# Two of four batches of a layer norm moved from ScalarE to VectorE, at the end of both attentions

### What does this kernel compute?

```python
# block L1 (L2 has the same order, with its own weights and an exact gelu)
ctx = jnp.einsum('bhqk,bhkd->bhqd', probs, v)
ctx = ctx.transpose(0, 2, 1, 3).reshape(B, S, D)
x = x + (ctx @ Wo + bo)
h = _ln(x) * g2 + beta2            # _ln: (x - mean) / sqrt(var + eps)
ff = _gelu2(h @ W1 + b1) @ W2 + b2
return x + ff
```

### What was edited?

Of group 0's four batches, VectorE now norms the first two, between the copy of the last batch's context products (`copy_ctx(B - 1)`) and that batch's reciprocal and context; ScalarE norms the last two. VectorE's wait for its own means moves up with it. TensorE's `turn(0)` waits for both signals, `p_first` and the new `p_half`.

```diff
@@ TensorE, feed_forward
                 def turn(g):
                     n = NG * l + g + 1
-                    pe.wait_ge(*((p_first, 2 + l + 1) if g == 0 else (m_n, n - 1 - l)))
+                    if g:
+                        pe.wait_ge(m_n, n - 1 - l)
+                    else:
+                        pe.wait_ge(p_first, 2 + l + 1)
+                        pe.wait_ge(p_half, l + 1)
@@ ScalarE
-            def normed_here(dst, src, g):
-
-                for j in range(GB):
+            def normed_here(dst, src, g, first=0):
+
+                for j in range(first, GB):
                     b = GB * g + j
                     ins = af(dst[:, g % 2, j, :], src[:, b, :], ACT.Identity, bias=NMR[:, b:b + 1], scale=NY[:, b:b + 1])
                 ins.then_inc(p_first, 1)
@@ ScalarE, end of attention
                 act.wait_ge(p_mean, 2 + l)
-                normed_here(cS, V if l else X, 0)
+                normed_here(cS, V if l else X, 0, 2)
@@ VectorE
-            def normed(dst, src, g, done):
-                for j in range(GB):
+            def normed(dst, src, g, done, last=GB):
+                for j in range(last):
                     b = GB * g + j
                     ins = v.tensor_scalar(dst[:, g % 2, j, :], src[:, b, :], NY[:, b:b + 1], NMR[:, b:b + 1], ALU.mult, ALU.add)
                 ins.then_inc(done, 1)
@@ VectorE, end of attention
                 mean_of(3 + 2 * l, 0, to_act=True)
                 copy_ctx(B - 1)
+                dve.wait_ge(p_mean, 2 + l)
+                normed(cS, x1, 0, p_half, 2)
                 row_sums(B - 1)
                 context(B - 1)
-                dve.wait_ge(p_mean, 2 + l)
                 normed(cS, x1, 1, m_n)
```

More of the change, by code:

```diff
@@ L241, in build @@
             "normed", "transposed", "xT_ready", "x_back", "x_natural", "qk_ready", "q_evacuated", "k_evacuated", "v_product", "v_ready"))
-        p_mean, p_first = sem("means_for_act"), sem("normed_by_act")
+        p_mean, p_first, p_half = sem("means_for_act"), sem("normed_by_act"), sem("normed_half")
         km_zero, bo_sum = sem("k_copies_zeroed"), sem("bo_plus_bv_wo")
```

### What does the profiler show before the change?

How to read it: one execution, slowest core, us unless ns; L and a number is a source line. 1 busy time by engine, 2 the same in 40 slices (tenths; PEclk the granted TensorE clock), 3 DMA queues, 4 the chain that set the end, 5 groups by cost and what they waited for, 6 DMA issues and landing times.

```text
span 330.0 us, 8893 instructions
## 1 busy us (share of the span) xinstructions
PE 298.5 (90%) x2985; PEld 208.0 (63%) x2985; DVE 235.1 (71%) x1484; ACT 244.0 (74%) x501; POOL 189.0 (57%) x236
## 2 busy tenths in 40 slices
PE   3998897799999999979999967999999999799995
PEld 2785455566566666847786554656666668476784
DVE  6585865878787787764286656988988867666265
ACT  6838748798999998965454467999999989654722
POOL 7870038888898989133120097989889880641000
PEclk9999999999999999999999979999999999999999
DMA  6999429999999800000000300000000000000012
GB/s 190 258 225 230 115 79 239 229 232 211 233 226 214 204 2 3 2 0 0 2 0 25 89 17 2 3 1 3 3 2 3 1 2 3 0 2 0 0 47 84
DMA packets 45037, 26.25 MB, mean 80 GB/s; under 512 B 2368, under 2 KB 43840, under 8 KB 44992
## 3 DMA queue, kind: packets, MB, share of 16 engines
q1 hardware_dynamic: 44704, 25.35, 35.6%
q10 hardware_dynamic: 288, 0.33, 0.3%
HBM read 20.95 MB, written 1.05 MB: 67 GB/s over the span
## 4 chain that ended last, share of the span: by engine, by line
PE 45%; POOL 22%; DVE 19%; ACT 6%; issue 5%; DMA 2%; SPq 0%; DVEq 0%; POOLq 0%; ACTq 0%
POOL WORK L386 16%; DVE WORK L1341 8%; PE P L763 8%; PE P L746 8%; PE P L603 6%; PE P L624 6%; PE P L649 3%; PE P L529 2%; DMA WORK<-in_x 2%; PE P L613 2%; DVE ST L1159 2%; PE P L710 1%; PE P L634 1%; DVE WORK L1229 1%; DVE V L1461 1%
## 5 line engine op out<-in xcount | busy, mean ns | idle before, releaser
L386 POOL TENSOR_TENSOR WORK<-WORK,MX 128x1024 f32<-128x1024 f32 x64 | 120.1, 1897 | 48.8 <-DVE MX L1341 48.3
L624 PEld LDWEIGHTS P<-CST,WORK 128*128 128x128 f32 x512 | 57.0, 142 | 25.7 <-issue 22.7
L624 PE MATMUL P<-CST,WORK 128*128 128x128 f32 x512 | 68.6, 277 | 3.9 <-ACT WORK L1018 2.7
L1341 DVE CUSTOM_DVE_ANT_0 WORK<-P,FS 128x128 f32<-128x128 f32 x256 | 56.5, 286 | 18.2 <-PE P L603 18.2
L1018 ACT ACTIVATE WORK<-WORK 128x1024 f32<-128x1024 f32 x64 | 67.5, 1055 | 1.1 <-POOL WORK L386 1.0
L1341 DVE CUSTOM_DVE_ANT_0 WORK<-P,CST 128x128 f32<-128x128 f32 x256 | 56.5, 286 | 14.0 <-PE P L603 14.0
L649 PE MATMUL P<-WORK,VP 128*32 128x128 f32 x1024 | 41.2, 279 | 2.8 <-DVE gcm L1324 2.8
L1341 DVE DVE_READ_ACCUMULATOR2_ANT MX<- 128x1 f32 x512 | 42.6, 83 | 0.0
L603 PE MATMUL P<-KM,QF 32*128 32x512 f32 x256 | 36.5, 640 | 1.6 <-DVE MX L1341 1.5
L1027 ACT ACTIVATE WORK<-P 128x512 f32<-128x512 f32 x64 | 34.7, 594 | 2.5 <-PE P L624 1.7
L1030 ACT ACTIVATE WORK<-P 128x1024 f32<-128x1024 f32 x32 | 32.3, 1008 | 3.2 <-PE P L624 3.2
(11 more groups left out here) (179 smaller groups left out, 541.3 us busy)
## 6 DMA issues: line engine op xcount, KB each, us to landing
FS<-in_fside_Bx16xSxS SPq DMA_DIRECT2D x64, 256.0 KB, 6.4
WORK<-in_x SPq DMA_DIRECT2D x4, 256.0 KB, 3.5
KM<-WORK SPq DMA_DIRECT2D x16, 64.0 KB, 1.9
WF<-in_w_ff SPq DMA_DIRECT2D x2, 512.0 KB, 7.1
KM<-FS SPq DMA_DIRECT2D x16, 64.0 KB, 1.9
out<-WORK SPq DMA_DIRECT2D x3, 256.0 KB, 2.3
WA<-in_w_attn SPq DMA_DIRECT2D x1, 512.0 KB, 5.9
V<-MSK SPq DMA_DIRECT2D x2, 256.0 KB, 6.7
```

The lines of the kernel that those rows point to most:

```text
L386: pool.tensor_tensor(SE[:, c, :, :], SE[:, c, :, :], MX[:, c, :, None].to_broadcast([128, HU, S]), ALU.subtract).then_inc(a_sub, 1)
L624: ins = tr(P[:, 4 + half, S * j:S * j + S], SE[:, v % 4, HQ * half + j, :], ident)
L1341: ins = v.tensor_tensor_reduce(SE[:, c, hh, :], ps[:, j, :], bias, 1.0, -3.0e38, ALU.add, ALU.max, accum_out=MX[:, c, hh:hh + 1])
```

### How long did it take before?

| | before |
|---|---|
| time, median of 3 runs | 333.19 us (332.38 to 334.11) |
| time of the profiled execution | 331.82 us |
| span of the profiled execution | 330.0 us |
| TensorE matmul busy | 298.5 us (90%) |
| ScalarE busy | 244.0 us (74%) |
| VectorE busy | 235.1 us (71%) |
| GpSimd busy | 189.0 us (57%) |

### What was expected?

The chain of waits was taken to run through TensorE's first feed-forward transposes, waiting for group 0's layer norm. Twice 0.75 us gave 1.5 us, from 333.2 to 331.7 us, range 330.5 to 333.2.

### Faster or slower?

The changed kernel takes 328.81 us (median, 328.72 to 330.19) where the kernel before takes 333.20 us (332.38 to 334.11).

The account below looks back on a forecast made before the run.

Parts of the forecast that it names:

- ScalarE's half of the norm: At the handover, ScalarE norms two batches instead of four behind its table load and ends 0.8 us sooner.
- VectorE's half is free: Before the last context, VectorE's two batches cost about 0.55 us, fall in 0.53 us of idle time, end before ScalarE's.
- The rival in which they delay the attention's last context: VectorE's batches delay the last context's reciprocal by 0.55 us per attention: 1.1 us more, 334.3 us; no own chance given.
- What is won should reach the end: After each handover, later work moves up with the transposes by about 0.75 us, and the kernel's end gains twice that.
- Nothing that runs on a clock of its own crosses the handover: At each handover, nothing independently timed holds the gain back; no time was put on this.

### Why was the prediction wrong: the wait was sized right, the clock behind it was left out?

The change acts at the handover, where an attention ends and its feed-forward begins: TensorE pauses there until the first group's layer norm is ready.

**ScalarE's half of the norm: right.** It was forecast to end about 0.8 us sooner, still starting right behind its table load. The four batches took 1.65 us and two take 0.88 us; TensorE's wait went from 1.43 to 0.66 us in the first attention and from 1.38 to 0.62 us in the second.

**VectorE's half is free: right.** Its two batches were put at 0.55 us in an idle stretch of 0.53 us. They take 0.59 us, and the reciprocal after them comes 0.02 us later than before, counted from the start of ScalarE's table load. The rival in which they delay the attention's last context and the kernel takes 334.3 us didn't come about.

**"What is won should reach the end", 0.75 us at each of two handovers: nearly right.** With the clock at 0.996 and over, the fastest execution before took 330.11 us and the fastest after 328.72 us, 1.39 us less. Twice 0.77 is 1.54; of this, the traces show 0.19 us given back in the second feed-forward (see the last section).

**"Nothing that runs on a clock of its own crosses the handover": this step failed.** TensorE's own clock does, and the forecast put its part at nothing. The main cause of the measured outcome beyond the forecast is that the pause at the handover often made TensorE fall to 1.2 GHz for the next 3.4 us, in the middle of dense matmuls, and that the shorter pause no longer does so. The number that shows it: with nine extra transposes, whose results nothing reads, put into each old pause on TensorE, and nothing moved or shortened, the kernel took 330.38 us instead of 332.41 (ratio 0.994, 0.992 to 0.996), although TensorE did more work and ScalarE's norm took its 1.65 us as before. In a second trace of the unchanged kernel, the granted clock is 0.50 from 144.0 to 147.4 us and from 283.9 to 287.3 us, right behind both handovers, and these two stretches cost about 1.3 and 1.5 us. Over the eight traces, an unfilled pause of 1.4 us was followed by half clock at 3 of 6 handovers; a pause of 0.66 us or less, or a filled one, at none of 10.

The sum then reads: about 1.4 us from the waits and 2.0 us from the clock at the handovers, which the filling measured by itself. That is 3.4 us, where the two comparisons gave 4.4 us (333.20 against 328.81) and 4.0 us (332.96 against 328.93). No run shows where the remaining 1.0 and 0.6 us come from. Chance has a part in it: the unchanged kernel had medians of 333.20, 332.41 and 332.96 us in three sets of runs, and the filling was held against the lowest of these. The number of slow stretches differs from execution to execution.

What misled: the page of the kernel before gave a mean clock of 0.993 and one slow slice at 192 us, and this looked like something far from the change. Its profiled execution (331.82 us) was also faster than the median (333.19 us) by 1.4 us, which is one such stretch. A sum on this one trace had nothing in it about the handovers' clock, as it happened to keep full clock at both.

The Trainium skill, "TensorE: Matmul & The Clock Gate", in its part on the HAM clock gate, says that activity releases the throttle, that this gate has only two levels, and that the monitor runs free and isn't reset when a kernel starts. The traces agree on the levels: the granted clock is 1.00 or 0.50 apart from the slices in which it changes. They fit the rest: TensorE was busy for the same 1.64 of 3.50 us before the first handover in two executions of the same kernel, of which one then ran at 0.50 and the other at 1.00.

Left open: why the clock still falls near 60, 192 or 202 us in some executions, also after the change; and spreads that the mean clock doesn't explain. The kernel before with its pauses filled took 330.19 and 331.55 us, both at 0.995; the changed kernel with its pause filled took 328.63 us at 0.997 and 329.50 us at 0.999. All eight executions of the unchanged kernel at 0.994 or 0.995 took 332.15 to 332.83 us, 2.0 us and more above its fastest. By an estimate from the mean clock (0.5 to 0.6% of 330 us lost, twice that at half clock) they have room for one stretch of 3.4 us only, and none in the traces cost over 1.5 us. No trace shows one of the eight.

### What carries over to other kernels?

A wait in front of dense matmuls on TensorE, like the 1.4 us here, can have two prices: its own length, and the chance that the clock is at half speed just behind it. Here the second was the larger: shortening the two waits gave about 1.4 us, filling them 2.0. Before a small gain is summed up from one trace, hold the mean clock and time of the profiled execution against the others: where the median is clearly above the profiled one (here by 1.4 us) and its clock is lower, stretches at half clock may be missing from the trace, and the pauses are the places to look. Where a pause can't be shortened, extra transposes into unused columns that end before the awaited data comes are worth a try: here they gave 2.0 us with no other change.

### What did the runs show of the hardware that was not expected?

More work on TensorE made the kernel faster: 18 additional transposes (nine in each of two pauses) brought it from 332.41 to 330.38 us. A pause of 1.43 us, among other short ones, was enough for the clock to fall in some executions and not in others. Each stretch at half clock that began while TensorE worked lasted 3.4 us, and the four that could be priced from traces cost between 0.95 and 1.5 us; no run shows why the cost differs.

Moving one stream of work up made it meet another that stayed. GpSimd's additions start when VectorE has normed group 1, and this didn't move; VectorE's statistics of the last group moved up. The timeline of the kernel before:

```profile
286.28 1.27 POOL L434 TENSOR_TENSOR V<-V,X 128x512 f32<-128x512 f32 x1
...
288.00 0.15 DVE L1176 TENSOR_TENSOR MV<-ST 128x8 f32<-128x8 f32 x1
288.08 0.15 DVE L1177 TENSOR_TENSOR NT<-ST 128x8 f32<-128x8 f32 x1
```

and of the changed kernel:

```profile
285.25 1.27 POOL L434 TENSOR_TENSOR V<-V,X 128x512 f32<-128x512 f32 x1
...
286.22 0.34 DVE L1180 TENSOR_TENSOR MV<-ST 128x8 f32<-128x8 f32 x1
286.48 0.16 DVE L1181 TENSOR_TENSOR NT<-ST 128x8 f32<-128x8 f32 x1
```

VectorE's small operation now starts while GpSimd's is under way, takes 0.34 instead of 0.15 us, and ends 0.04 us after it; what follows on VectorE comes 0.19 us later, counted from the handover, and the last leg, from there to the end of the span, is 48.24 instead of 48.05 us. The two other traces with the whole change, one of them with the pause filled, show the same, with 0.34 and 0.35 us. So does the kernel with the change in the second attention alone (0.34 us); with the change in the first attention alone, the operation takes 0.15 us as before. From the second handover's transposes to TensorE's last matmul it is 44.29 us in all four traces with the change there, and 44.09 to 44.11 us in the three without it that kept full clock there. The statistics just ahead (`BATCH_NORM_STATS2`, one input) overlap the same addition and take 0.87 us before and after. That the two engines get in each other's way is inferred from these times: no kernel was run in which one of the two operations is moved. The Trainium skill, "SBUF — State Buffer", in its section on the two sides of SBUF, says that VectorE and GpSimd take turns on a shared pair of ports, which a VectorE operation with two SBUF inputs and a GpSimd one that reads SBUF lock against each other for the whole instruction; the end of the one right behind the other agrees with this.
